# Rotary products of two tiles as one VectorE instruction, and their sum on VectorE instead of GpSimd

### What does this kernel compute?

```
def rotary_xpos(q, k):
    ...
    q = q * cos * scale + rotate_half(q) * sin * scale
    k = k * cos / scale + rotate_half(k) * sin / scale
    return (q, k)

def _layer(x, wqkv, qs, ksc, wo, lg, lb, w1, b1, w2, b2):
    h = shift_token(x)
    qkv = h @ wqkv
    q, k, v = jnp.split(qkv, 3, axis=-1)
    ...
    q = l2norm(q) * qs
    k = l2norm(k) * ksc
    q, k = rotary_xpos(q, k)
    o = local_attention(q, k, v)
    ...
```

### What was edited?

`raw` and `rot` become two halves of one buffer, `both`, laid out by pair of tiles, half, and tile. One VectorE instruction multiplies both halves of two tiles by both tables (the tables are read with a stride of zero over the two tiles). A second VectorE instruction adds the halves of two tiles into `qk`; it is issued after the products of the next pair. GpSimd makes no sums in the layers' rotation any more. ScalarE's refill of a slot and TensorE's first scores wait for the new count of pairs (`turned`). The steps of the norms are issued between whole pairs instead of between single products, and `group_sum` and `floor_sums` change places with them.

```diff
--- before.py
+++ after.py
@@ -266,9 +266,9 @@
         xn_tok, h_tok = (oT[:, q, :].rearrange("p (t d) -> p t d", d=D) for q in range(2))
 
         prob, probT = (z[:, :, :].rearrange("p (s g) (h k) -> p s g h k", g=2, h=4) for z in (a_prob, a_probT))
-        raw, rot = sb("raw", [P, RAWS, CH]), sb("rot", [P, RAWS, CH])
+        both = sb("both", [P, RAWS // 2, 2, 2, CH])
         sq = sb("sq", [P, SQUARES, CH])
-        log_s, rstd_s = raw, rot
+        log_s, rstd_s = both[:, 0, 0, :, :], both[:, 0, 1, :, :]
         rT = sb("rT", [24, 2, CH], BF16)
         gel = sq[:, 4:4 + GELS, :]
         floor = H_sb[:, :, 0:CH]
@@ -302,7 +302,8 @@
         tok_norm, row_norm = sem("tokens_normed_twice"), sem("tokens_normed")
         mm_full = sem("product_ready")
         drained = [sem(f"bank{b}_drained") for b in range(RING)]
-        raw_rdy, prod_rdy, sum_rdy = sem("raw_copied"), sem("rotary_products"), sem("rotated")
+        raw_rdy, prod_rdy, sum_rdy, turned = (sem(n) for n in (
+            "raw_copied", "rotary_products", "group_sums_rotated", "rows_rotated"))
         a_centred = sem("group_sum_centred")
         ss_done = sem("squares_summed")
         side_full, side_free = sem("norms_spread_aside"), sem("keys_scaled_aside")
@@ -357,6 +358,10 @@
 
             return c * 2 + k if br < 0 else 4 + br * 16 + c * 8 + k
 
+        def rows_pair(l, c, k):
+
+            return (l * CHUNKS + c) * B_QK // 2 + k // 2
+
         def side_n(l, c, k):
             return (l * CHUNKS + c) * 4 + k
 
@@ -406,7 +411,7 @@
                     w = width(bc(l, c, k))
                     sp.wait_ge(raw_rdy, jb + 2)
                     for r in range(2):
-                        sp.dma_start(rot[r::2, slot:slot + 2, 0:w], raw[1 - r::2, slot:slot + 2, 0:w])\
+                        sp.dma_start(both[r::2, slot // 2, 1, :, 0:w], both[1 - r::2, slot // 2, 0, :, 0:w])\
                           .then_inc(rot_rdy[slot // 2], 16)
                     if c == CHUNKS - 1 and k == B_QK - 2:
                         if l:
@@ -445,10 +450,9 @@
                 for c in range(CHUNKS):
                     w = width(ac(c))
                     for k in range(2):
-                        j = pair(-1, c, k)
                         taken(pool, USE0["a_proj"] + c * 4 + 2 * k)
                         taken(pool, USE0["a_proj"] + c * 4 + 2 * k + 1)
-                        pool.tensor_tensor(sq[:, c if k else 2 + c, 0:w], raw[:, j, 0:w], rot[:, j, 0:w],
+                        pool.tensor_tensor(sq[:, c if k else 2 + c, 0:w], both[:, c, 0, k, 0:w], both[:, c, 1, k, 0:w],
                                            ALU.add).then_inc(sum_rdy, 1)
 
                 pool.wait_ge(zero_set, 3)
@@ -479,21 +483,7 @@
                     g = V_L + l * VL_N + VL_G
                     pool.tensor_scalar(w1_g[:, l, :], w1_s[:, l, :], vec_s[:, g:g + 1], None, ALU.mult).then_inc(folded, 1)
 
-                def rotated(l, c, k):
-
-                    j, s = pair(l, c, k), bc(l, c, k)
-                    if l and c == 0 and k == 0:
-                        pool.wait_ge(win_scored, on(l, 0))
-                    slot = (j - 4) % RAWS
-                    pool.wait_ge(prod_rdy, j - 4 + 1)
-                    pool.tensor_tensor(qk[:, qk_tile(k), s], raw[:, slot, 0:width(s)], rot[:, slot, 0:width(s)],
-                                       ALU.add).then_inc(sum_rdy, 1)
-
-
                 for l in range(LAYERS):
-                    for c in range(CHUNKS):
-                        for k in range(B_QK):
-                            rotated(l, c, k)
                     for t in range(1, TILES):
                         pool.wait_ge(win_rec, pool_tiles(l, t) + 1)
                         p = prob[:, t % 2, 1, :, :]
@@ -756,7 +746,7 @@
                         for i in range(USE0[f"wo{l}"] - RING, USE0[f"wo{l}"]):
                             taken(pe, i)
                         pe.wait_ge(side_free, side_n(l, 0, 3) + 1)
-                        pe.wait_ge(sum_rdy, pair(l, 1, B_QK - 1) + 1)
+                        pe.wait_ge(turned, rows_pair(l, 1, B_QK - 1) + 1)
                     if t == CHUNK_TILES[1][0]:
                         pe.wait_ge(side_free, side_n(l, 1, 3) + 1)
                     dst = s_bank[t % 2]
@@ -869,6 +859,7 @@
                     n = A_FF * c + q
                     if n == 0:
                         pe.wait_ge(hn_rdy, CHUNKS)
+                        pe.wait_ge(folded, 1)
                     if n in (1, 2, 3):
                         pe.wait_ge(a_hidden_kept[0], n)
                     if n == 6:
@@ -1077,9 +1068,9 @@
                     i, jb, w = qk_use(l, c, k), pair(l, c, k) - 4, width(bc(l, c, k))
                     act.wait_ge(mm_full, i + 1)
                     if jb >= RAWS:
-                        act.wait_ge(sum_rdy, 4 + jb + 1 - RAWS)
+                        act.wait_ge(turned, (jb - RAWS) // 2 + 1)
                     g = V_L + l * VL_N + VL_QS + qk_tile(k) // 4
-                    act.activation(raw[:, jb % RAWS, 0:w], bank[:, i % RING, 0:w], ACT.Identity,
+                    act.activation(both[:, jb % RAWS // 2, 0, jb % 2, 0:w], bank[:, i % RING, 0:w], ACT.Identity,
                                    scale=vec_s[:, g:g + 1]).then_inc(raw_rdy, 1)
                     if jb >= SQUARES:
                         act.wait_ge(ss_done, (jb - SQUARES) // 4 + 1)
@@ -1330,26 +1321,33 @@
 
                 def group_rotate(c, k):
 
-                    j, i, s = pair(-1, c, k), USE0["a_proj"] + c * 4 + 2 * k, ac(c)
+                    i, s = USE0["a_proj"] + c * 4 + 2 * k, ac(c)
                     w = width(s)
-                    for n, (b, dst) in enumerate(zip((V_BQ, V_BQR) if k else (V_BK, V_BKR), (raw, rot))):
+                    for n, b in enumerate((V_BQ, V_BQR) if k else (V_BK, V_BKR)):
                         dve.wait_ge(mm_full, i + n + 1)
-                        dve.scalar_tensor_tensor(dst[:, j, 0:w], bank[:, (i + n) % RING, 0:w], bias[:, b:b + 1],
+                        dve.scalar_tensor_tensor(both[:, c, n, k, 0:w], bank[:, (i + n) % RING, 0:w], bias[:, b:b + 1],
                                                  tab_s[:, 4 + n, s], ALU.add, ALU.mult).then_inc(drained[(i + n) % RING], 1)
 
-                def turn_tiles(l, q, between=lambda n: None):
-
-
-                    c = q * 2 // B_QK
-                    for k in range(q * 2 % B_QK, q * 2 % B_QK + 2):
-                        jb, s, r = pair(l, c, k) - 4, bc(l, c, k), 2 if k < 4 else 0
-                        slot, w = jb % RAWS, width(s)
-                        dve.wait_ge(rot_rdy[slot // 2], 32 * (jb // RAWS + 1))
-                        dve.tensor_tensor(raw[:, slot, 0:w], raw[:, slot, 0:w], tab_s[:, r, s], ALU.mult)
-                        between(2 * (k % 2))
-                        dve.tensor_tensor(rot[:, slot, 0:w], rot[:, slot, 0:w], tab_s[:, r + 1, s],
-                                          ALU.mult).then_inc(prod_rdy, 1)
-                        between(2 * (k % 2) + 1)
+                def times_tables(l, q):
+
+                    c, k = q * 2 // B_QK, q * 2 % B_QK
+                    n, s, r = rows_pair(l, c, k), bc(l, c, k), 2 if k < 4 else 0
+                    w = width(s)
+                    z = both[:, n % (RAWS // 2), :, :, 0:w]
+                    dve.wait_ge(rot_rdy[n % (RAWS // 2)], 32 * (n // (RAWS // 2) + 1))
+                    dve.tensor_tensor(z, z, tab_s[:, r:r + 2, s].unsqueeze(2).to_broadcast([P, 2, 2, w]),
+                                      ALU.mult).then_inc(prod_rdy, 1)
+
+                def rotated(l, q):
+
+                    c, k = q * 2 // B_QK, q * 2 % B_QK
+                    n, s = rows_pair(l, c, k), bc(l, c, k)
+                    t, w = qk_tile(k), width(s)
+                    if l and q == 0:
+                        dve.wait_ge(win_scored, on(l, 0))
+                    dve.wait_ge(prod_rdy, n + 1)
+                    dve.tensor_tensor(qk[:, t:t + 2, s], both[:, n % (RAWS // 2), 0, :, 0:w],
+                                      both[:, n % (RAWS // 2), 1, :, 0:w], ALU.add).then_inc(turned, 1)
 
                 def apart(c):
 
@@ -1602,34 +1600,43 @@
                     def scale(c, k):
                         s = bc(l, c, k)
                         dve.wait_ge(side_full, side_n(l, c, k) + 1)
-                        dve.wait_ge(sum_rdy, pair(l, c, k) + 1)
+                        dve.wait_ge(turned, rows_pair(l, c, k) + 1)
                         z = qk[:, qk_tile(k), s]
                         dve.tensor_tensor(z, bank[:, 4 + 2 * (k % 2), 0:width(s)], z, ALU.mult).then_inc(side_free, 1)
 
                     if l == 0:
                         even(1)
+                    def norm_steps(c, steps_):
+
+                        for n in steps_:
+                            norms(c, n)
+
                     for q in range(B_QK):
-
-                        if q == 6:
-                            floor_sums(1)
-                        if q < 5:
```

(30 more changed lines are left out.)

### What does the profiler show before the change?

The page is one execution under the profiler, slowest core; times in us unless marked ns, Lnnn a source line. Parts: engine busy times, 40 slices in busy tenths (PEclk is TensorE's granted clock), DMA queues, the critical chain, the costliest instruction groups (busy, mean ns, idle before and its releaser), DMA issues.

```text
span 204.0 us, 4221 instructions; the slowest of 8 cores (197.9 to 204.0 us)
## 1 busy us (share of the span) xinstructions
PE 174.4 (85%) x1610; PEld 113.1 (55%) x1618; DVE 133.6 (65%) x305; ACT 113.2 (55%) x302; POOL 52.6 (26%) x66
## 2 busy tenths in 40 slices
PE   7699989994995879899898988977777979999983
PEld 2468557661561427557787656644221537787562
DVE  2556596329599972799833254699995399673453
ACT  2213556994372650698824688666141289954450
POOL 6014960005376510022210000365660002420000
PEclk9759999997599995899999999999996699999998
DMA  5999900043121053000000001433114300000001
GB/s 134 261 331 323 309 39 5 0 159 129 51 92 62 3 129 77 0 3 3 2 3 2 0 0 34 137 120 124 52 26 102 80 0 6 0 3 3 0 0 52
DMA packets 7372, 14.58 MB, mean 71 GB/s; under 512 B 820, under 2 KB 5560, under 8 KB 6968
## 3 DMA queue, kind: packets, MB, share of 16 engines
q1 hardware_dynamic: 7352, 14.31, 23.1%
HBM read 7.09 MB, written 0.26 MB: 36 GB/s over the span
## 4 chain that ended last, share of the span: by engine, by line
PE 40%; DVE 36%; ACT 10%; DMA 6%; issue 4%; SPq 1%; POOL 1%; ACTq 0%; DVEq 0%
DVE rot L1350 9%; PE bank L514 8%; DVE raw L1348 6%; PE bank L990 4%; PE bank L863 4%; DMA rot<-raw 4%; PE bank L772 3%; DVE negb L1431 3%; DMA first_s<-first 3%; ACT a_prob L1156 3%; PE bank L585 2%; ACT a_prob L1163 2%; PE bank L643 2%; PE bank L787 2%; PE bank L508 2%
## 5 line engine op out<-in xcount | busy, mean ns | idle before, releaser
L489 POOL TENSOR_TENSOR qk<-raw,rot 128x256 f32<-128x256 f32 (+2 forms) x32 | 30.0, 938 | 64.4 <-DVE rot L1350 64.4
L1156 ACT ACTIVATE a_prob<-bank,negb,inv_norm 128x128 f32<-128x128 f32 x40 | 17.9, 471 | 13.1 <-DVE negb L1428 10.9
L1350 DVE TENSOR_TENSOR rot<-rot,tab_s 128x256 f32<-128x256 f32 (+2 forms) x32 | 23.2, 726 | 0.0
L1082 ACT ACTIVATE raw<-bank,first_s 128x256 f32<-128x256 f32 (+2 forms) x32 | 16.5, 515 | 10.3 <-PE bank L514 7.8
L514 PE MATMUL bank<-hT,wb_s 128*128 128x256 f32 (+2 forms) x64 | 20.9, 444 | 0.7 <-DVE hT L1487 0.7
L500 POOL TENSOR_TENSOR a_prob<-a_prob,recb 128x512 f32<-128x512 f32 x8 | 8.3, 1042 | 50.5 <-DVE recb L1455 50.5
L1348 DVE TENSOR_TENSOR raw<-raw,tab_s 128x256 f32<-128x256 f32 (+2 forms) x32 | 16.6, 519 | 6.0 <-DMA rot<-raw 6.0
L508 PE MATMUL bank<-idle_s 128*128 128x512 bf16 (+1 forms) x52 | 16.7, 424 | 2.6 <-DVE idle_s L1496 1.2
L514 PEld LDWEIGHTS bank<-hT,wb_s 128*128 128x128 f32 x64 | 12.0, 203 | 6.1 <-issue 2.4
L990 PE MATMUL bank<-hT,w_g 128*128 128x256 f32 (+5 forms) x48 | 13.2, 401 | 2.1 <-DVE oT L1665 1.3
L1086 ACT ACTIVATE sq<-bank 128x256 f32<-128x256 f32 (+2 forms) x32 | 13.5, 423 | 0.0
(11 more groups left out here) (183 smaller groups left out, 361.5 us busy)
## 6 DMA issues: line engine op xcount, KB each, us to landing
rot<-raw SPq DMA_DIRECT2D x16, 128.0 KB, 2.1
rot<-raw SPq DMA_DIRECT2D x12, 160.0 KB, 2.2
wb_s<-wb SPq DMA_DIRECT2D x2, 768.0 KB, 16.7
tab_s<-tabs SPq DMA_DIRECT2D x1, 1280.0 KB, 15.7
late_s<-late SPq DMA_DIRECT2D x1, 1152.0 KB, 20.2
fold_s<-fold SPq DMA_DIRECT2D x1, 1098.0 KB, 18.5
vS<-vB SPq DMA_DIRECT2D x4, 256.0 KB, 3.1
rot<-raw SPq DMA_DIRECT2D x4, 192.0 KB, 2.6
```

The source lines that it names most:

```text
L489: pool.tensor_tensor(qk[:, qk_tile(k), s], raw[:, slot, 0:width(s)], rot[:, slot, 0:width(s)], ALU.add).then_inc(sum_rdy, 1)
L1082: act.activation(raw[:, jb % RAWS, 0:w], bank[:, i % RING, 0:w], ACT.Identity, scale=vec_s[:, g:g + 1]).then_inc(raw_rdy, 1)
L1156: ins = act.activation(prob[:, t % 2, 0, h, :], s_bank[t % 2][:, 0, h * P:(h + 1) * P], ACT.Exp, bias=negb[:, t % 2, 0, h:h + 1], scale=scale,
L1350: dve.tensor_tensor(rot[:, slot, 0:w], rot[:, slot, 0:w], tab_s[:, r + 1, s], ALU.mult).then_inc(prod_rdy, 1)
```

### How fast was the old version?

| | before |
|---|---|
| time, median of 3 runs (all) | 204.31 us (203.8 to 205.65) |
| profiled execution: slowest core's span, other cores | 204.0 us, 197.9 to 203.5 us |
| busy: PE, VectorE, ScalarE, GpSimd | 174.4, 133.6, 113.2, 52.6 us |
| chain that ended last: PE, VectorE, ScalarE, DMA | 40%, 36%, 10%, 6% |
| rotary products in that chain (L1350, L1348) | 9% and 6% |
| row exchange, issue to landing (256, 320, 384 columns) | 2.1, 2.2, 2.6 us |
| mean granted clock, die 0 and die 1 | 0.962, 0.956 |

### Did it help?

The kernel now needs 3.4% less time.

| | before | after |
|---|---|---|
| time, median | 204.64 us (4 runs, 203.8 to 205.65) | 197.33 us (4 runs, 196.12 to 197.61) |
| slowest core's span in the profile | 204.0 us | 195.8 us |
| busy: PE, VectorE, ScalarE, GpSimd | 174.4, 133.6, 113.2, 52.6 us | 170.7, 125.2, 112.8, 22.5 us |
| chain: PE, VectorE, ScalarE, DMA | 40, 36, 10, 6% | 46, 26, 12, 8% |

The ratio of after to before is 0.9662, 95% interval 0.958 to 0.9745: faster by 3.4%. The median before includes one run more than the one ahead of the prediction. A kernel's executions fall into a fast and a slow state (the 213.43 us of the kernel before, further down, is a slow one); medians and ranges here are over all runs, ratios over the fast ones alone.

The account below looks back on a forecast made before the run. VectorE was taken to set the pace in both rotation stages. Savings of about 1 to 1.5 us in layer 0 and about 2 us in layer 1 gave 204.3 - 3.2 = 201.1 us, range 198.2 to 204.6.

Parts of the forecast that it names:

- VectorE set the pace of the rotation: Both rotation stages: VectorE sets the pace, in layer 1 almost without a pause for 24.0 us.
- a GpSimd sum costs VectorE time: Rotation: a 320-column product costs VectorE 0.41 us from start to start, the next, beside a GpSimd sum, 1.07.
- The new costs: Rotation, per pair of tiles: one merged product at 1.4 us and one sum at 0.75 us on VectorE, 2.15 together.
- The bound of 6.4 us per layer: Rotation: 0.8 us less for each of eight pairs, at most 6.4 us per layer if nothing else binds.
- the discount for late refills of the slots: Rotation: later slot refills leave VectorE idle between pairs; of at most 6.4 us per layer, only part is kept.
- layer 1's term: Layer 1's rotation: about 2 us of the saving is kept and reaches the kernel's end.
- Layer 0's: Layer 0's rotation: about 1 to 1.5 us is kept, as VectorE also waits for TensorE early in the stage.
- The rival, TensorE idling and losing clock: Rotation: paired refills starve the exchange, TensorE idles; some 1 us per layer added, 206.5 us; slower by over 1%: 0.10.

### Why the prediction had the direction right and the size wrong

The main cause of the measured outcome: GpSimd's sums read SBUF, and while one ran, a VectorE instruction with two SBUF inputs could not proceed. The 32 sums held up VectorE in both rotation stages, where VectorE set the pace. The change took them away. With GpSimd adding 32 unused sums beside the changed kernel it took 210.07 us instead of 197.33; with 32 fills in their place, which read nothing, 196.81 us.

- That VectorE set the pace of the rotation was right: in layer 1 the stage was 24.0 us on every core before and 19.4 to 19.5 after, and the whole kernel followed.
- That a GpSimd sum costs VectorE time though it runs on another engine was right. It had been read from two neighbouring products of 320 columns, 0.41 us alone and 1.07 beside a sum. The prediction took this as a stretch and named no mechanism; the product ends 0.35 us after the sum ends, and an instruction with a PSUM operand keeps its 0.48 us, so it is a wait for a shared read path. On the Trainium skill's page "SBUF — State Buffer", "Who interferes with whom", this is the exclusive use of a port pair; the fills, which changed nothing, agree with it.
- The new costs were sized right: 1.4 and 0.75 us were estimated for a pair's product and sum of 320-column tiles, 1.40 and 0.74 were measured, and the saving per such pair was 0.81 us (0.8 predicted). The bound of 6.4 us per layer, eight pairs at this rate, was still too high: layer 1's stage lost 4.6. Its instructions, added up from start to start, say why. The 16 sums had held VectorE for 8.8 us, not for 16 times 0.66, that is 10.6: a hold was 0.67 us at most, about 0.5 where it fell on a product of 256 columns or a norm step, and 0.34 to 0.5 where an instruction with a PSUM operand had run beside the sum's first part. Merging gave back another 1.7. Against that stand 5.4 us for the eight pair sums on VectorE, and 0.5 because norm steps now stand one behind the other: 8.8 + 1.7 - 5.4 - 0.5 = 4.6.
- The step that failed is the discount for late refills of the slots. It said that refills released a pair later would starve the exchange and VectorE would idle between pairs, and it cut 6.4 us to 2 in layer 1 and to 1 to 1.5 in layer 0. VectorE did not starve: in layer 1's rotation it was busy 19.12 of 19.40 us on the profiled core. ScalarE did wait for VectorE's sums, 1.22 us before one refill, but the exchange still landed in time: a pair's slots were free at 136.70 us, refilled by 138.41, exchanged by 141.16, and its product began at 141.19 with VectorE busy all the while. No merged product of any core waited more than 0.02 us for its exchange, but for the first of each layer. With ten slots instead of eight layer 1's rotation was no shorter (19.5 us). The prediction named the cost of an exchange rightly (over 3 us from copy to product; 137.95 to 141.16 us here) and never set it against the work that covers it: between a sum that frees slots and the product that needs them again VectorE has two pairs' products and sums to do, 2 x 2.14 us at 320 columns, and norm steps and other work besides. Here the loop took 4.46 us and that work 4.49. So the cover was just enough; with ten slots the exchange landed 1.1 us or more ahead of its product, and that gained no time.
- By terms, the forecast of 3.2 us against the measured 7.3: layer 1's term, sized at 2 us, measured 4.1: 4.6 in the stage, less 0.45 that came back before the window scores. Layer 0's, sized at 1 to 1.5, measured 4.0 in the stage, of which about 2 came back in the stages behind it, some 0.6 as a longer wait for TensorE after the first scaling; how much of the rest is TensorE's clock was not separated. The 0.6 us of an earlier start had no term, and nothing ties it to the change. The two misses had opposite signs: with no discount at all, the bound of 6.4 us per layer would have forecast 12.8 us.
- The rival, TensorE idling and losing clock, did not come about in the changed kernel as a whole: the median granted clock of the dies is 0.964 and 0.962 against 0.962 and 0.956. On single cores it fell at the end of layer 0's rotation (0.62 for 4 us on the slowest).
- Of the two parts, each was undone alone. With four products per pair instead of one, and the sums on VectorE, the kernel took 199.13 us; with merged products and the sums on GpSimd it took 204.95 us, not to be told from before (ratio 0.9953, 0.9887 to 1.0019). So merging alone bought nothing that can be measured (up to 1.7 us of that stage went to a late exchange), and it is worth 1.6 us of layer 1's stage once GpSimd is out of the way. The new places of the norm steps were not tried by themselves; they were in that kernel too, so together with the merge they brought nothing that can be measured while GpSimd made the sums, and in layer 1 they cost 0.5 us of VectorE's time by the sum above.

### What carries over to other kernels?

A sum given to GpSimd was not free for VectorE here, because it read SBUF beside VectorE instructions with two SBUF inputs. Before counting such work as free, look in the timeline for instructions of one shape with two durations, and lay GpSimd's timeline beside them. If the longer ones end just after a GpSimd instruction ends, moving that work to VectorE costs its own time there (0.74 us for a pair's sum) and gives back the holds (two of 0.67 at most; add them up instruction by instruction, since many are shorter). Before cutting a gain for a late feed, set the time of the feed loop (here 4.46 us from freed slots to the landed exchange) against the work that its buffers cover (4.49 us).

### What did the runs show of the hardware that was not expected?

- The hold hardly depends on the size of the instruction that is held: beside sums of 256 columns a norm step of 32 columns went from 0.18 to 0.71 us and a product of 256 from 0.41 to 0.94, both 0.53 longer; beside sums of 320 a product of 320 went from 0.48 to 1.15.
- It goes both ways: a GpSimd sum of 320 columns took 0.86 us beside an instruction with a PSUM operand and 1.04 when a VectorE product was already running; over all sums the mean was 938 ns before, and 1402 ns when it had to get in between VectorE's long merged instructions.
- GpSimd fills beside the same VectorE instructions cost nothing measurable: products 1387 ns with them, 1386 without.
